# Peeling the first turn of the expert loop, with the second product of tile 0 set ahead of the first product of tile 1

**Profile.** The page is one execution under the profiler, slowest core; times in us unless marked ns, Lnnn a source line. Parts: engine busy times, 40 slices in busy tenths (PEclk is TensorE's granted clock), DMA queues, the critical chain, the costliest instruction groups (busy, mean ns, idle before and its releaser), DMA issues.

```text
span 207.2 us, 4164 instructions
## 1 busy us (share of the span) xinstructions
PE 180.9 (87%) x1298; PEld 119.4 (58%) x1299; DVE 129.7 (63%) x376; ACT 97.8 (47%) x204; POOL 56.4 (27%) x72
## 2 busy tenths in 40 slices
PE   3999889999999999999697777799999999988550
PEld 2566447756465566677476654357667766555430
DVE  2779997899999797126558679434546444444410
ACT  3345572878695875103231430255576556572200
POOL 0188840000000000000000001713654457556433
PEclk9999988999999999999999999999999999999976
DMA  4929800000000000799600246210324331134330
GB/s 118 301 45 327 305 4 0 3 2 3 0 3 0 3 0 5 259 353 370 236 0 5 66 130 248 85 51 2 56 37 71 55 51 32 37 54 62 50 43 6
DMA packets 14458, 18.00 MB, mean 87 GB/s; under 512 B 2454, under 2 KB 11211, under 8 KB 14315
## 3 DMA queue, kind: packets, MB, share of 16 engines
q1 hardware_dynamic: 11323, 14.22, 20.7%
q0 software_dynamic: 2832, 3.51, 9.8%
q10 hardware_dynamic: 288, 0.07, 0.2%
HBM read 15.24 MB, written 3.12 MB: 89 GB/s over the span
## 4 chain that ended last, share of the span: by engine, by line
PE 46%; DMA 24%; DVE 16%; issue 8%; ACT 2%; POOL 1%; POOLq 0%; DVEq 0%
DMA out_dram<-A_space,dest_i 23%; PE ps L1239 8%; PE ps L1220 7%; PE ps L1254 6%; PE ps L1353 5%; PE ps L1367 4%; PE ps L1296 3%; PE ps L1463 2%; PE ps L1265 2%; DVE ss L856 2%; PE ps L1290 2%; DVE acc L814 2%; PE ps L1276 1%; PE ps L1189 1%; DMA cst_sb<-cst_dram 1%
## 5 line engine op out<-in xcount | busy, mean ns | idle before, releaser
L556 ACT ACTIVATE arena<-ps,ones_c 125x626 f32<-125x626 f32 x40 | 29.3, 782 | 11.9 <-PE ps L1239 11.9
L1478 PE MATMUL ps<-arena,hT_uT 128*128 x112 | 28.5, 400 | 4.0 <-DVE y_rows L1136 4.0
L509 POOL DMA_INDIRECT out_dram<-A_space,dest_i x14 | 22.2, 1588 | 30.8 <-DMA out_dram<-A_space,dest_i 23.1
L687 ACT ACTIVATE hT_uT<-ps,cols_sb 128x128 f32<-128x128 f32 x56 | 16.1, 367 | 28.8 <-PE ps L1471 28.7
L1463 PE MATMUL ps<-arena,yT 128*128 x56 | 26.6, 597 | 0.6 <-issue 0.3
L1478 PEld LDWEIGHTS ps<-arena,hT_uT 128*128 128x128 f32 x112 | 21.0, 197 | 7.9 <-issue 5.4
L493 POOL DMA_INDIRECT gT<-x2n_rows,token_i x1 | 1.3, 1297 | 82.0 <-DVE token_i L1100 82.0
L682 ACT ACT_TABLE_LOAD x13 | 16.7, 1283 | 9.9 <-issue 9.2
L794 DVE TENSOR_TENSOR arena<-arena,w 128x630 f16<-128x630 f16 (+1 forms) x48 | 20.5, 470 | 0.0
L1296 PE MATMUL ps<-zeros 128*128 128x313 bf16 x98 | 17.3, 328 | 3.4 <-DMA cst_sb<-cst_dram 3.4
L1239 PE MATMUL ps<-qkT 32*125 32x313 f32 x160 | 18.7, 473 | 1.1 <-ACT qkT L548 0.9
(11 more groups left out here) (202 smaller groups left out, 274.8 us busy)
## 6 DMA issues: line engine op xcount, KB each, us to landing
arena<-fw_dram SPq DMA_DIRECT2D x16, 512.0 KB, 7.8
qk_space<-fb_dram SPq DMA_DIRECT2D x1, 1024.0 KB, 11.5
wqkv_sb<-wqkvT_dram SPq DMA_DIRECT2D x2, 384.0 KB, 4.9
x2n_rows<-y SPq DMA_DIRECT2D x5, 125.0 KB
out_dram<-acc SPq DMA_DIRECT2D x1, 625.0 KB
gw_sb<-gw_dram SPq DMA_DIRECT2D x2, 256.0 KB, 4.9
x_sb<-x_dram SPq DMA_DIRECT2D x2, 224.0 KB, 4.1
cst_sb<-cst_dram SPq DMA_DIRECT2D x1, 433.0 KB, 5.3
```

What stands on the lines that cost most here:

```text
L509: nc.gpsimd.indirect_dma_start(out=out[:, :], out_offset=bass.IndirectOffsetOnAxis(ap=dest_i[:, g:g + 1], axis=0), in_=y_all[:, g * C:(g + ...
L556: nc.scalar.activation(P[:, n % SLOTS, :, 0:HALF], ps[0:R, b:b + 2, 0:HALF], ACT.Square, bias=ones_c[0:R, 0:1]).then_inc(squares_ready, 1)
L687: nc.scalar.activation(hT_t[:, m, :], ps[:, 1, m * 128:(m + 1) * 128], ACT.Gelu, bias=b).then_inc(gelu_ready, 1)
L1478: last = nc.tensor.matmul(ps[:, 3, 0:C], hT_t[:, m, :], arena[:, bass.ds(e * EXPERT + (KC * HID + m * C), C)], start=(m == 0), stop=(m == ...
```

**Starting point.**

| | us |
|---|---|
| time, median of 3 runs (lowest, highest) | 208.81 (207.58, 210.47) |
| the profiled execution: its time, its span | 209.06, 207.2 |
| busy in the span: TensorE, VectorE, ScalarE, GpSimd | 180.9, 129.7, 97.8, 56.4 |
| chain of waits, share of the scatters' DMA | 23% |
| the 14 scatters: first issue, last issue, median from issue to landing | 142.9, 202.4, 3.7 |
| 18 matmuls of `keep_warm` in one go, from 123.34 | 2.56 |
| `down` of tile 0: start, duration | 139.05, 1.89 |

**Reference program.**

```python
x = x + gnn(layernorm(x)) + mix(layernorm(x))
xf = layernorm(x)
probs = softmax(xf @ gate_w + gate_b)
top2_vals, top2_idx = top_k(probs, 2)
cw = zeros((N, 8)).at[arange(N)[:, None], top2_idx].add(top2_vals)
for w1, b1, w2, b2, we in experts:          # 256 -> 512 -> 256
    acc = acc + we[:, None] * (gelu(xf @ w1 + b1) @ w2 + b2)
out = x + acc
```

**Change tried.** The first turn of the loop is written out ahead of it, on VectorE and on TensorE, in another order: `down` of tile 0 ahead of `up` of tile 1, and `copy_y` of tile 0 ahead of `copy_up` of tile 1. Eight matmuls of `keep_warm` stand ahead of that `down`. The loop itself is the same and begins at tile 1; ScalarE and GpSimd are not touched.

```diff
@@ VectorE @@
             copy_xT(1)
             copy_x(2)
 
-            with dve.Fori(0, n_tiles - 1) as g:
+            copy_y(0)
+            copy_up(1)
+            copy_xT(2)
+            copy_x(3)
+            with dve.Fori(1, n_tiles - 1) as g:
                 copy_up(g + 1)
                 copy_xT(g + 2)
                 copy_x(g + 3)
@@ TensorE @@
             turn_x(1)
             keep_warm(3, 6)
 
-            with pe.Fori(0, n_tiles - 1) as g:
+            turn_h(0)
+            keep_warm(8, 6)
+            down(0, expert_of(0))
+            up(1, expert_of(1))
+            turn_x(2)
+            with pe.Fori(1, n_tiles - 1) as g:
                 turn_h(g)
                 up(g + 1, expert_of(g + 1))
                 turn_x(g + 2)
```

**Predicted.** From 142.94 us the scatters bind the kernel, each waiting for the last's landing; scatter 1's delay of 1.9 us outweighs scatter 0's lead of 1.0 us and carries to the end: 210.7 us forecast, range 208.7 to 212.4.

**Effect.** The edit cost 0.71% of the run time.

The changed kernel takes 209.28 us (median of 22 runs) against 208.98 us of the kernel before (22 runs beside it). Some runs of both kernels fall in a slower state of the chip, and the ratio leaves those out, so the ratio says more than the two medians: it is 1.0071, with a 95% interval of 1.0047 to 1.0096. The change costs 0.7%, about 1.5 us (1.0 to 2.0).

A forecast was written before the change was run, and what follows sets the result against it.

The forecast's parts named there:

- The stage is bound by the scatters, and TensorE's order matters only where a tile comes too late: From 142.94 us to the end: each scatter waits for the last landing, and 0.90 us pass before the next starts.
- The first `down` starts about 1.0 us earlier, and the first scatter with it: Tile 0: `down` no longer waits behind `up` of tile 1, so scatter 0 starts near 142.0 us instead of 142.94.
- The eight fillers fit into the wait for the GELU: Ahead of the first `down`: fillers of about 1.1 us fit into 1.35 us between `turn_h`'s end and the GELU's end.
- From the end of the first `down` to the end of the second, 7.55 us: TensorE's way to tile 1: `up` begins near 139.95 us when the first `down` ends; the second ends about 147.5.
- The second scatter starts 1.9 us later, and the time grows by that: Scatter 1 starts near 149.4 us instead of 147.51; the twelve scatters behind it carry the delay to the end.
- The steps of the sum: Durations of `up`, `copy_up`, `turn_h`, issue and `down` to about 147.5 us, then 2.0 us to scatter 1.
- The way to the other side: Tile 1 still comes by scatter 0's landing; the chain keeps the first scatter's 1.0 us, giving 207.8 us.

**Why the prediction was right.**

The main cause: with `down` of tile 0 ahead of `up` of tile 1, tile 1 is done too late for its turn in the row of scatters. The second scatter starts 13.60 us after the stage's first `turn_h`, where it started after 11.50, and GpSimd's wait before it ends by VectorE's tile 1 and no longer by the landing of the first scatter. Every later scatter follows at the old pace, so the delay reaches the end: 0.71% more time (0.47 to 0.96), about 1.5 us; in the trace the last scatter starts 2.42 us later.

- *The stage is bound by the scatters, and TensorE's order matters only where a tile comes too late.* It held. Before, all 13 scatters after the first waited for the landing of the one ahead; after, 12 of 13 do. From the second scatter's start to the last's, 54.89 us passed before and 55.21 after; over the other kernels of this study it was 54.64 to 55.59, so the 0.3 us lie within what this stretch varies by.
- *The first `down` starts about 1.0 us earlier, and the first scatter with it.* Right in its mechanism, a little too large: the first scatter came 0.81 us earlier. The 0.26 us between the end of the GELU and the start of `down` had been left out of the sum.
- *The eight fillers fit into the wait for the GELU.* They did: without them the first two scatters started at 6.13 and 13.58 us, with them at 6.12 and 13.60.
- *From the end of the first `down` to the end of the second, 7.55 us.* It took 7.39 us (138.30 to 145.69). In the old order the same work stands in another row: `up` of tile 1 runs while ScalarE does the GELU of tile 0, and `down` of tile 0 runs while VectorE copies `up`'s result. Taken out of that row, `up` of tile 1 no longer hides the GELU, and nothing hides the copy. The Trainium skill ("TensorE: Matmul & The Clock Gate", section "Step-by-step: what each phase is for") says that matmuls stay in program order and that only weight loads are pulled ahead. No run here tests that: TensorE stood idle for 0.57 us before the second `turn_h`, but `up` of tile 2, behind it in the program, was not ready either, as its input is copied by VectorE behind `copy_up` of tile 1 and that copy began at 140.66 us, 0.13 us before `turn_h` did.
- *The second scatter starts 1.9 us later, and the time grows by that.* In the trace it was 2.10 us at the second scatter; in the time, 1.5 us with an interval of 1.0 to 2.0. Where the rest went is not shown. The stages ahead of the change begin the first `turn_h` between 133.64 and 136.58 us in the six traces, and the runs of the kernel before that the ratio counts spread from 206.39 to 209.22 us. A kernel with the change but without its eight fillers took 209.31 and 209.63 us in its two runs at the higher clock, 2.1 us above the mean of the kernel before beside it; two runs are too few to settle it. The steps of the sum make 149.5 us for the second scatter (147.5 and 2.0) where 149.4 was written. The time came out at 209.28 us where 210.7 was forecast; part of this is the starting point, 208.81 us as the median of three runs, where the runs counted in the ratio average 207.81.
- *The way to the other side: the next `up` slips in while the copy runs, tile 1 still comes in time, and the first scatter's lead is kept.* It did not happen. The next `up` could not slip in, as its own input was copied later; the slack of tile 1, from its end to the landing of the first scatter, was 0.48 us and its delay 2.6 us (10.12 to 12.75 us into the stage).

Three other kernels tie the cost to tile 1's lateness. With the turn written out but in the old order, the kernel took 0.5% less than before (ratio 0.9904 to 0.9992), so the code itself costs nothing. In that old order, 2.56 us of idle matmuls behind the first `down` left the first scatter at its place, moved the second by 1.83 us and the last by 1.66, and cost time: 1.2% against the kernel before (0.35 to 2.0), or some 0.65% without the one of four runs that had a clearly lower clock. With the changed order kept and `up` of tiles 1 and 2 cut to half, the second scatter came 1.5 us sooner, the last 1.8 us sooner, and the ratio to the kernel before was 1.003 (1.0004 to 1.0056); this overlaps the interval of the change, so here the trace is the stronger evidence.

The lead of the first scatter was not worth anything, since the row has to wait behind it for tile 1. It would have been worth up to 0.8 us with tile 1 in time, by estimate; no run shows that case for this order. With the turn written out in the old order, where tile 1 did come in time, a lead of 0.39 us of the first scatter was still 0.29 us at the last.

**What to carry to other kernels.**

Where outputs leave in a row and each waits for the one before, what counts is the latest of the items against their turns, not the first one's start: work out the slack of the second item before moving the first ahead. A software pipeline's first turn is no spare room: an order that finishes one tile sooner takes away the work that hid the next tile's copy and activation. And compare two traces from the start of the changed stage; here the spans differ by 0.4 us and the stage by 2.4.

**What the runs showed of the hardware.**

Most of the 2 us between the two traces comes from TensorE's clock, in code that all these kernels share, some 100 us ahead of the change: at 28 us the kernel before is 0.3 us behind, at 34 us 1.9. The first profile below is of the kernel before, windows of 1 us on TensorE (columns: window, length, busy time with instructions, granted clock, DMA share, GB/s); the second is of the kernel after.

```profile
28.00:29.00 1.00, 0.82 (x10) 1.00 0.00 0
29.00:30.00 1.00, 1.00 (x9) 0.59 0.00 0
30.00:31.00 1.00, 1.00 (x6) 0.50 0.00 0
31.00:32.00 1.00, 1.00 (x6) 0.50 0.00 0
32.00:33.00 1.00, 1.00 (x9) 0.70 0.00 0
33.00:34.00 1.00, 1.00 (x12) 1.00 0.00 0
```

```profile
28.00:29.00 1.00, 1.00 (x12) 1.00 0.00 0
29.00:30.00 1.00, 1.00 (x14) 1.00 0.00 0
30.00:31.00 1.00, 1.00 (x11) 1.00 0.00 0
```

In the kernel before the clock fell from full speed, 2.4 GHz, to half, 1.2 GHz, for about 3 us, after a stretch in which TensorE waited off and on (busy 0.26 to 0.91 in each microsecond from 24 to 29). In the kernel after TensorE waited off and on there too (busy 0.33 to 0.85 from 24 to 28), and the clock stayed at full speed; what made the difference is not shown. The 20 matmuls at that place took 3.76 us before and 2.50 after. In the profiled run without fillers the clock stood at half from about 27 to 34 us, and the stage began at 136.58. Both profiles have a mean granted clock of 0.974, so the mean doesn't show it: in the kernel after the clock was at half from 197 us to the end, about 10 us, and in the kernel before for about 7 us of that end.

The scatter of a tile, up to 128 rows of 1 KB added to HBM (1250 rows in the 14 scatters), takes 3.2 to 3.9 us from issue to landing in the traces of the kernels before and after, and 0.9 us more pass until the next one starts. The Trainium skill ("DMA: Bandwidth & Descriptors", section "Anatomy of one DMA — SWDGE (gpsimd) path") gives about 2.0 us plus the bytes at 436 GB/s, which would be an estimated 2.3 us for a full tile of 131 KB. The traces show a median of 3.7 us before and 3.8 after, and that is the figure to plan with here.
